# Attention with squared-relu weights on one core: the relu and the mask bound as one VectorE operation on the scores' PSUM banks

## The chip, the cores and the metric

One core of one Trainium2 chip runs the whole program. The metric is the device time of one execution in microseconds (us), the median of the runs. The engines are TensorE (PE in the profile, its weight loads PEld), VectorE (DVE), ScalarE (ACT), GpSimd (POOL), and SyncE (SP), which only issues DMAs here.

## The reference

The block is cross-attention and then a mixture of experts, for 16 batches of 256 tokens and 512 channels, 16 heads of 32. The attention has no exponential:

```
scores = einsum('bqhd,bshd->bhqs', rq, rk) / sqrt(32)
scores = where(mask, -1e32, scores)
t = relu(scores + nbias);  t = t * t
attn = t / (t.sum(-1) + 1e-32)
x = x + (attn @ rv) @ Wo.T            # rq from layernorm(x), rk and rv from the context
x = x + experts(layernorm(x))         # grouped top-k of 16 experts, 4 per token, and a shared expert
```

The mask hides keys beyond a batch's valid length.

## The kernel before

The program has four stages one after the other: stage_attend, stage_route, stage_experts, stage_combine. Only stage_attend is touched. It goes through the 16 batches with every engine's instructions written out in a fixed order (body(i) in each engine's block). Each engine runs its own list in order and waits on semaphores.

Precise products are made of three passes: each operand is split into a high part (rounded to fp32r, copied by ScalarE) and a low part (the difference, by VectorE or GpSimd). So for each source there is a pair of steps: tokens_high and tokens_low, queries_high and queries_low, keys_high and keys_low, output_high (ScalarE) and output_low (GpSimd).

The 16 heads of batch i are taken in four chunks c of four heads. For a chunk, scores(i, c) writes K-by-Q scores for two key tiles (st = 0, 1) to the tile `sc`, four banks that are filled again for the next chunk. Then:

- relu(i, c), ScalarE, line 545: reads the banks, scales, adds the bias, clips at 0, writes probs; two instructions of 128x1024 (counted by the semaphore `positive`). scores(i, c + 1) waits for them.
- apply_mask(i, c), VectorE, line 723: the minimum of probs and `bound` (0 where masked, the largest float elsewhere), both in SBUF; two instructions.
- square(i, c), ScalarE, line 552.
- attend(i, c), TensorE, line 409: weights times values, and the sums; it waits for divide(i, c - 1) too, because all chunks use one bank `av`.
- divide(i, c), VectorE, lines 728 to 733: adds epsilon, takes the reciprocal (1.75 us), multiplies to o_all.

TensorE's order in body(i), with j = i - 1 (whose output projection and gate are finished here) and n = i + 1 (whose projections are made ahead):

scores 0, o_unit(j) twice, transposes(n, 0), scores 1, transposes(n, 1), k_unit(n, 0), attend 0, q_unit(n, 0), scores 2, xn2t_unit(j) twice, attend 1, gate_unit(j), scores 3, q_unit(n, 1), attend 2, k_unit(n, 1), attend 3, v_unit(n) twice.

VectorE's order: apply_mask 0, residual(j), tokens_low(n, 0), apply_mask 1, tokens_low(n, 1), keys_low(n, 0), normalise2(j), divide 0, queries_low(n, 0), moments1(n + 1), apply_mask 2, divide 1, normalise1(n + 1), apply_mask 3, divide 2, queries_low(n, 1), keys_low(n, 1), make_bound(n), divide 3.

ScalarE's order, around relu(i, 3):

```
output_high(i, 1)
if back:
    gate_out(j)
relu(i, 3)
expert_high(nth_half(i) + 1)
square(i, 3)
```

The experts' weights are split in the same stage, as a side job: each half of an expert is loaded to `part`, ScalarE copies the high part (expert_high, line 579), GpSimd subtracts (expert_low, line 296, 128x1536), SyncE stores both. Two halves are done in a batch, a third one at the end of the first two and the last two batches. GpSimd also makes the context's low part (line 290) and the reciprocal deviation rstd (lines 283 and 286), for which normalise1 and normalise2 (line 668) wait. GpSimd's order in body(i): context_low(n), expert_low, inverse_std for j, output_low 0 and 1, inverse_std for i + 2, expert_low, output_low 2 and 3.

Of the kernel before, what the change touches and what calls it, by code (L numbers as in the profile page):

```python
# [24 lines left out]
ALU = mybir.AluOpType  # L25
ACT = mybir.ActivationFunctionType
# [41 lines left out]
def stage_attend(nc, T, keep):  # L68
# [12 lines left out]
    with ExitStack() as ctx:  # L81
        def sb(name, shape, dt=F32):
            return ctx.enter_context(nc.sbuf_tensor(name, shape, dt))

        def sem(name):
# [6 lines left out]
        ones = sb("ones", [P, HEAD_DIM])  # L92
        minus_half = sb("minus_half", [P, ST])
        nbias = sb("nbias_all", [P, 1])
        x_in = sb("x_in", [P, ST, D])
        x_res = sb("x_res", [P, ST, D])
        ctx_in = sb("ctx_in", [P, C, S])
# [45 lines left out]
        w_high, ctx_high, xn_high, q_high, k_high, v_ready, xn2t_ready, gate_ready, o_high, part_high_ready = (  # L143
            sem(n) for n in ("w_high", "ctx_high", "xn_high", "q_high", "k_high", "v_ready", "xn2t_ready",
                             "gate_ready", "o_high", "part_high_ready"))
        positive, probs_ready = sem("positive"), sem("probs_ready")

        w_low, xn_low, stats1, var1, xn_ready, stats2, var2, xn2_ready, x1_ready, bound_ready = (
            sem(n) for n in ("w_low", "xn_low", "stats1", "var1", "xn_ready", "stats2", "var2", "xn2_ready",
# [39 lines left out]
        @block.sync  # L189
        def _(sp):  # L190
            def load(dst, src, free, count, loaded):

                at_least(sp, free, count)
                sp.dma_start(dst, src).then_inc(loaded, 16)

            def load_part(e, h, nth):
                load(part[:], pick(parts, e, h), part_low_ready, nth, part_loaded)

            def store_part(e, h, nth):
                at_least(sp, part_high_ready, nth + 1)  # L200
                sp.dma_start(pick(parts_high, e, h), part_high[:].bitcast(F32)).then_inc(part_stored, 16)
                at_least(sp, part_low_ready, nth + 1)
                sp.dma_start(pick(parts_low, e, h), part_low[:].bitcast(F32)).then_inc(part_stored, 16)

            def store(dst, src, ready, count, stored):
                at_least(sp, ready, count)
                sp.dma_start(dst, src).then_inc(stored, 16)

            def back_stores(j, i):
                store(pick(base_dram, j), x1[:], x1_ready, ST * (j + 1), base_stored)  # L210
                if i is not None:
                    load(x_res[:], pick(tokens, i), x1_ready, ST * i, res_loaded)
                store(pick(xn2_dram, j), xn2[:], xn2_ready, ST * (j + 1), xn2_kept)
                store(pick(T["xn2_t"], j), xn2_t[:], xn2t_ready, ST * (j + 1), xn2t_stored)

            staged = [probs[:, n, :, :, :].rearrange("p t h s -> p (t h s)").rearrange("p (c d) -> p c d", c=C)
                      for n in range(2)]
            load(ctx_in[:], pick(T["ctx_t"], 0), ctx_low, 0, ctx_loaded)
            load(staged[0], T["wk"], w_low, 0, w_loaded[0])
            load(x_in[:], pick(tokens, 0), xn_ready, 0, x_loaded)  # L220
            load(staged[1], T["wq"], w_low, 0, w_loaded[1])
            sp.dma_start(wg[:], T["wg"]).then_inc(consts_loaded, 16)
            sp.dma_start(nbias[:], T["nbias"].rearrange("(a b) -> a b", a=1).to_broadcast([P, 1])).then_inc(consts_loaded, 16)
            load(staged[0], T["wv"], w_low, 1, w_loaded[2])
            load(staged[1], T["wo"], w_low, 2, w_loaded[3])
            load(mask[:], pick(T["mask_t"], 0), bound_ready, 0, mask_loaded)
            load(x_in[:], pick(tokens, 1), xn_ready, ST, x_loaded)
            load(ctx_in[:], pick(T["ctx_t"], 1), ctx_low, 1, ctx_loaded)
            load(x_res[:], pick(tokens, 0), x1_ready, 0, res_loaded)
            load_part(0, 0, 0)  # L230

            def body(i, back=True, ahead2=True, more=True):
                split = [(*half, nth_half(i) + n) for n, half in enumerate(halves(i))]
                if ahead2:
                    load(x_in[:], pick(tokens, i + 2), xn_ready, ST * (i + 2), x_loaded)
                    load(ctx_in[:], pick(T["ctx_t"], i + 2), ctx_low, i + 2, ctx_loaded)
                store_part(*split[0])
                load_part(*split[1])
                if back:
                    back_stores(i - 1, i)  # L240
                else:
                    at_least(sp, bound_ready, ST)
                if more:

                    sp.dma_start(mask[:], pick(T["mask_t"], i + 1)).then_inc(mask_loaded, 16)
                store_part(*split[1])
                for half in split[2:]:
                    load_part(*half)
                    store_part(*half)
                if more:  # L250
                    load_part(i + 1, 0, split[-1][2] + 1)

            body(0, back=False)
            body(1)
            with sp.Fori(2, B - 2) as i:
                body(i)
            body(B - 2, ahead2=False)
            body(B - 1, ahead2=False, more=False)
            back_stores(B - 1, None)
            for e in range(B, HEADS):  # L260
                for h in range(2):
                    load_part(e, h, nth_half(e) + h)
                    store_part(e, h, nth_half(e) + h)
            sp.wait_ge(xn2_kept, 16 * B)
            sp.wait_ge(base_stored, 16 * B)
            sp.wait_ge(xn2t_stored, 16 * B)
            sp.wait_ge(part_stored, 64 * JOBS)
# [66 lines left out]
        def _(pe):  # L334
# [50 lines left out]
            def scores(i, c):  # L385
                at_least(pe, q_ready, 2 * i + c // 2 + 1)
                at_least(pe, k_ready, 2 * i + c // 2 + 1)
                at_least(pe, positive, 8 * i + 2 * c)
                for st in range(ST):
                    tile = slice(st * P, (st + 1) * P)  # L390
                    for k, (left, right) in enumerate(((0, 0), (0, 1), (1, 0))):
# [123 lines left out]
        def _(act):  # L515
# [13 lines left out]
            def queries_high(n, u):  # L529
                at_least(act, q_done, 2 * n + u + 1)  # L530
                at_least(act, scores_ready, 4 * (n - 1) + 2 * (u + 1))
                copy(q_t[:, 0, 2 * u:2 * u + 2, :],
                     psum[:, (2, 0)[u], :].rearrange("p (c s) -> p c s", c=2)).then_inc(q_high, 1)

            def keys_high(n, u):
                at_least(act, k_done, 2 * n + u + 1)
                at_least(act, scores_ready, 4 * (n - 1) + 2 * (u + 1))
                copy(k_t[:, 0, 2 * u:2 * u + 2, :], psum[:, 1, :].rearrange("p (c s) -> p c s", c=2)).then_inc(k_high, 1)

            def relu(i, c):  # L540

                at_least(act, av_ready, 4 * i + c - 1)
                at_least(act, scores_ready, 4 * i + c + 1)
                for st in range(ST):
                    nc.scalar.activation(probs[:, c % 2, st, :, :], sc[:, :, st, :], ACT.Relu,  # L545
                                         bias=nbias[:, 0:1], scale=scale).then_inc(positive, 1)

            def square(i, c):
                for st in range(ST):
                    at_least(act, masked, 8 * i + 2 * c + st + 1)  # L550
                    x = probs[:, c % 2, st, :, :].rearrange("p h s -> p (h s)")
                    nc.scalar.activation(x, x, ACT.Square).then_inc(probs_ready, 1)  # L552

            def v_out(n, t):
                at_least(act, v_done, ST * n + t + 1)
# [24 lines left out]

            def body(i, back=True, more=True):
                j, n = i - 1, i + 1
                relu(i, 0)
                if more:
                    context_high(n)
                square(i, 0)
                expert_high(nth_half(i))
                if more:
                    tokens_high(n, 0)
                relu(i, 1)  # L590
                if more:
                    tokens_high(n, 1)
                square(i, 1)
# [1 line left out]
                    keys_high(n, 0)  # L595
                    queries_high(n, 0)
                output_high(i, 0)
                relu(i, 2)
                if back:
                    xn2t_out(j, 0)  # L600
                    xn2t_out(j, 1)
# [1 line left out]
                output_high(i, 1)  # L603
                if back:
                    gate_out(j)
                relu(i, 3)
                expert_high(nth_half(i) + 1)
                square(i, 3)
                if more:
# [46 lines left out]
        def _(dve):  # L656
# [42 lines left out]
            def make_bound(i):  # L699

                at_least(dve, mask_loaded, 16 * (i + 1))
                at_least(dve, masked, 8 * i)
                big = float(np.finfo(np.float32).max)
                for t in range(ST):
                    nc.vector.tensor_scalar(bound[:, t, :], mask[:, t, :], -big, big, ALU.mult, ALU.add).then_inc(bound_ready, 1)

            def queries_low(n, u):
                at_least(dve, q_high, 2 * n + u + 1)
                nc.vector.tensor_tensor(q_t[:, 1, 2 * u:2 * u + 2, :],
                                        psum[:, (2, 0)[u], :].rearrange("p (c s) -> p c s", c=2),  # L710
                                        q_t[:, 0, 2 * u:2 * u + 2, :].bitcast(F32), ALU.subtract).then_inc(q_ready, 1)

            def keys_low(n, u):
                at_least(dve, k_high, 2 * n + u + 1)
# [1 line left out]
                                        k_t[:, 0, 2 * u:2 * u + 2, :].bitcast(F32), ALU.subtract).then_inc(k_ready, 1)  # L716

            def apply_mask(i, c):
                at_least(dve, bound_ready, ST * (i + 1))
                for st in range(ST):  # L720
                    at_least(dve, positive, 8 * i + 2 * c + st + 1)
                    x = probs[:, c % 2, st, :, :]
                    nc.vector.tensor_tensor(x, x, bound[:, st:st + 1, :].to_broadcast([P, 4, S]), ALU.min).then_inc(masked, 1)  # L723

            def divide(i, c):

# [47 lines left out]
            weight_low(0)  # L774
            moments1(0)
            normalise1(0)
            weight_low(1)
            keys_low(0, 0)
            keys_low(0, 1)
# [948 lines left out]
```

## Time and profile before

| | before |
|---|---|
| median of 3 runs | 1892.04 us (1887.6 to 1892.9) |
| the profiled execution | 1888.05 us, span 1886.4 us |
| TensorE busy | 1677.4 us, 89% of the span |
| VectorE busy | 1150.6 us, 61% |
| ScalarE busy | 694.6 us, 37% |
| GpSimd busy | 713.1 us, 38% |
| mean granted TensorE clock | 0.933 of full speed |

The busy times are of the whole span; the attention stage is its first 757 us, and the durations below are of single instructions in it. Busy time of TensorE counts the modelled ends of pipelined matmuls.

### The profile page before, as it was taken

What the parts mean: (1) busy time and instruction counts of PE and PEld (TensorE: products, weight loads), DVE (VectorE), ACT (ScalarE), POOL (GpSimd) and SP (SyncE); (2) the same over time, 40 slices, a digit from 0 to 9 for tenths busy, and PEclk for the clock granted to TensorE, in tenths of its full rate; (3) what the DMA queues carried; (4) which work ended last, traced back from release to release, by engine and by line L of the source; (5) the groups of instructions that cost most, each with busy time, mean ns of one, the idle gap of its engine ahead of it and who ended that gap; (6) DMA issues with size and microseconds to landing.
All of it is one profiled execution on the core that took longest, in us unless ns stands there. A gap on an engine that the chain in (4) does not pass through costs nothing. (4 is left out here: it accounts for less than half of the span.)

```text
span 1886.4 us, 38985 instructions
## 1 busy us (share of the span) xinstructions
PE 1677.4 (89%) x11908; PEld 1388.2 (74%) x11909; DVE 1150.6 (61%) x1797; ACT 694.6 (37%) x1068; POOL 713.1 (38%) x891
## 2 busy tenths in 40 slices
PE   5889999999999986588949999999999999989992
PEld 4677777777777764478937888888888888868882
DVE  4777777777767764799733444444444444437785
ACT  4556656666556653111102222222222222221110
POOL 1444433344333433069412222222222222217776
PEclk9989999999999996689979999999999999999986
DMA  4555555554554455411135445565554555539987
GB/s 175 179 208 193 194 184 205 181 181 172 201 180 168 173 191 194 186 68 68 56 123 173 173 173 178 190 226 174 178 177 172 174 178 205 205 100 333 309 269 223
DMA packets 104523, 343.85 MB, mean 182 GB/s; under 512 B 12544, under 2 KB 14592, under 8 KB 99072
## 3 DMA queue, kind: packets, MB, share of 16 engines
q1 hardware_dynamic: 77216, 211.87, 31.5%
q0 software_dynamic: 27232, 131.09, 20.7%
q8 instruction: 33, 0.54, 0.1%
q14 instruction: 42, 0.34, 0.1%
HBM read 610.30 MB, written 132.12 MB: 394 GB/s over the span
## 5 line engine op out<-in xcount | busy, mean ns | idle before, releaser
L63 PE MATMUL up_ps<-expert_weights,rows_t 128*128 x1728 | 469.0, 409 | 10.7 <-DMA expert_weights<-weights_low 9.5
L63 PEld LDWEIGHTS up_ps<-expert_weights,rows_t 128*128 128x128 f32 x1728 | 305.5, 190 | 65.7 <-issue 15.0
L723 DVE TENSOR_TENSOR probs<-probs,bound 128x1024 f32<-128x1024 f32 x128 | 186.1, 1494 | 93.0 <-ACT probs L545 93.0
L1364 POOL DMA_INDIRECT rows<-xn_rows,token_of_place x144 | 145.5, 1010 | 223.4 <-PE rows_ps L1400 192.7
L63 PE MATMUL down_ps<-expert_weights,hidden_t 128*128 x864 | 222.3, 392 | 1.0 <-DVE hidden_t L1514 1.0
L63 PEld LDWEIGHTS down_ps<-expert_weights,hidden_t 128*128 128x128 f32 x864 | 158.8, 188 | 41.0 <-issue 1.3
L1595 POOL DMA_INDIRECT picked_rows<-sorted_y,place_of x128 | 145.8, 1139 | 71.9 <-issue 37.8
L296 POOL TENSOR_TENSOR expert_part_low<-expert_part,expert_part_high 128x1536 fp32r<-128x1536 f32 x36 | 143.0, 3971 | 70.9 <-ACT expert_part_high L579 70.9
L1470 ACT CAST rows_t<-rows_ps 128x512 fp32r<-128x512 f32 x144 | 84.5, 587 | 220.4 <-PE rows_ps L1400 220.3
L1510 DVE TENSOR_TENSOR hidden<-up_ps,silu_g 128x256 f32<-128x256 f32 x144 | 61.2, 425 | 156.2 <-ACT silu_g L1480 156.2
L301 POOL TENSOR_TENSOR o_t<-o_all,o_t 128x256 fp32r<-128x256 f32 x64 | 47.1, 735 | 280.9 <-ACT o_t L574 280.5
L552 ACT ACTIVATE probs<-probs 128x1024 f32<-128x1024 f32 x128 | 133.8, 1062 | 45.2 <-DVE probs L723 42.7
L1520 DVE COPY result<-down_ps 128x512 f32<-128x512 f32 x144 | 99.6, 692 | 76.9 <-PE down_ps L63 76.9
L545 ACT ACTIVATE probs<-attend_scores,nbias_all 128x1024 f32<-128x1024 f32 x128 | 135.7, 1112 | 10.6 <-PE attend_scores L394 10.2
L1504 DVE TENSOR_TENSOR rows_t<-rows_ps,rows_t 128x512 fp32r<-128x512 f32 x144 | 99.6, 692 | 59.9 <-ACT rows_t L1470 59.9
L63 PE MATMUL attend_banks<-xn_t,wq 128*128 128x256 f32 x768 | 118.8, 322 | 18.4 <-DVE xn_t L683 18.4
L63 PEld LDWEIGHTS attend_banks<-xn_t,wq 128*128 128x128 f32 x768 | 112.6, 229 | 28.6 <-DVE xn_t L683 16.8
L1514 DVE TENSOR_TENSOR hidden_t<-hid_ps,hidden_t 128x256 fp32r<-128x256 f32 x144 | 61.1, 425 | 112.4 <-ACT hidden_t L1475 112.4
L1091 POOL TENSOR_SCALAR lane_hot<-lanes,lane_of 128x128 bf16<-128x128 f32 x128 | 97.9, 783 | 55.9 <-DVE block_of L1217 55.9
L63 PE MATMUL shared_up_ps<-shared_tokens_split,shared_weights 128*128 128x256 f32 x768 | 96.2, 288 | 24.6 <-DMA shared_weights<-weights_low 22.3
L63 PE MATMUL attend_banks<-ctx_t,wk 128*128 128x256 f32 x768 | 103.7, 294 | 14.3 <-DVE wk L771 11.3
L1480 ACT ACTIVATE silu_g<-up_ps 128x256 f32<-128x256 f32 x144 | 55.3, 384 | 159.4 <-PE up_ps L63 159.4
(188 smaller groups left out, 2779.7 us busy)
## 6 DMA issues: line engine op xcount, KB each, us to landing
expert_weights<-weights_high POOLq DMA_DIRECT2D x144, 1536.0 KB
expert_weights<-weights_low POOLq DMA_DIRECT2D x144, 1536.0 KB
sorted_y<-result SPq DMA_DIRECT2D x144, 256.0 KB, 2.0
expert_part<-in_w_experts SPq DMA_DIRECT2D x36, 768.0 KB, 6.4
weights_high<-expert_part_high SPq DMA_DIRECT2D x36, 768.0 KB, 3.3
weights_low<-expert_part_low SPq DMA_DIRECT2D x36, 768.0 KB, 4.0
ctx_in<-in_ctx_t SPq DMA_DIRECT2D x16, 512.0 KB, 4.0
x_in<-in_x SPq DMA_DIRECT2D x16, 512.0 KB, 5.9
```

The lines of the kernel that those rows point to most:

```text
L63: instruction = nc.tensor.matmul(out, left, right, start=(first and n == 0 and k == 0), stop=(last and n == len(pairs) - 1 and k == 2))
L296: nc.gpsimd.tensor_tensor(part_low[:], part[:], part_high[:].bitcast(F32), ALU.subtract).then_inc(part_low_ready, 1)
L545: nc.scalar.activation(probs[:, c % 2, st, :, :], sc[:, :, st, :], ACT.Relu, bias=nbias[:, 0:1], scale=scale).then_inc(positive, 1)
L552: nc.scalar.activation(x, x, ACT.Square).then_inc(probs_ready, 1)
L723: nc.vector.tensor_tensor(x, x, bound[:, st:st + 1, :].to_broadcast([P, 4, S]), ALU.min).then_inc(masked, 1)
L1091: nc.gpsimd.tensor_scalar(lane_hot[:, n % RING, :], lanes[:], lane_of[:, n // NT, n % NT:n % NT + 1], None, ALU.is_equal).then_inc(lane_ho ...
L1364: pool.indirect_dma_start(rows[:, b % 4, :], None, xn2_rows, bass.IndirectOffsetOnAxis(ap=plan["token"][:, b:b + 1], axis=0), bounds_check ...
L1470: nc.scalar.copy(rows_t[:, s, 0, :], rows_ps[:, s, :]).then_inc(rows_high, 1)
L1504: nc.vector.tensor_tensor(rows_t[:, s, 1, :], rows_ps[:, s, :], rows_t[:, s, 0, :].bitcast(F32), ALU.subtract).then_inc(rows_ready, 1)
L1510: nc.vector.tensor_tensor(hidden[:, s, :], up_ps[:, s, F:2 * F], silu_g[:, s, :], ALU.mult).then_inc(hidden_ready, 1)
L1520: nc.vector.tensor_copy(result[:, turn, :], down_ps[:, turn % 2, :]).then_inc(result_ready, 1)
L1595: pool.indirect_dma_start(picked[:, s, k, :], None, T["sorted_y"], bass.IndirectOffsetOnAxis(ap=plan["place"][:, k, t:t + 1], axis=0), bou ...
```

## The change

The relu leaves ScalarE. VectorE reads the scores' banks itself and makes max(score, -bias), then the minimum with a bound from which the bias has been taken, and the square on ScalarE adds the bias: square(min(max(s, -b), bound - b) + b). The scale of 1/sqrt(32) moves into the copy that makes the high part of q, and into the low part. scores(i, c) now waits for the mask operation instead of the relu. make_bound becomes two operations on the whole tile, the second waiting for the first. The negated bias is made once, ahead of the batches.

```
-                at_least(pe, positive, 8 * i + 2 * c)
+                at_least(pe, masked, 8 * i + 2 * c)
...
-                copy(q_t[:, 0, 2 * u:2 * u + 2, :],
-                     psum[:, (2, 0)[u], :].rearrange("p (c s) -> p c s", c=2)).then_inc(q_high, 1)
+                nc.scalar.activation(q_t[:, 0, 2 * u:2 * u + 2, :],
+                                     psum[:, (2, 0)[u], :].rearrange("p (c s) -> p c s", c=2), ACT.Copy,
+                                     scale=scale).then_inc(q_high, 1)
...
-            def relu(i, c):
-
-                at_least(act, av_ready, 4 * i + c - 1)
-                at_least(act, scores_ready, 4 * i + c + 1)
-                for st in range(ST):
-                    nc.scalar.activation(probs[:, c % 2, st, :, :], sc[:, :, st, :], ACT.Relu,
-                                         bias=nbias[:, 0:1], scale=scale).then_inc(positive, 1)
...
-                    nc.scalar.activation(x, x, ACT.Square).then_inc(probs_ready, 1)
+                    nc.scalar.activation(x, x, ACT.Square, bias=nbias[:, 0:1]).then_inc(probs_ready, 1)
...
                 j, n = i - 1, i + 1
-                relu(i, 0)
...
-                relu(i, 1)
...
-                relu(i, 2)
...
-                relu(i, 3)
                 expert_high(nth_half(i) + 1)
                 square(i, 3)
...
-                for t in range(ST):
-                    nc.vector.tensor_scalar(bound[:, t, :], mask[:, t, :], -big, big, ALU.mult, ALU.add).then_inc(bound_ready, 1)
+                nc.vector.tensor_scalar(bound[:], mask[:], -big, big, ALU.mult, ALU.add).then_inc(open_ready, 1)
+                at_least(dve, open_ready, i + 1)
+                nc.vector.tensor_scalar(bound[:], bound[:], minus_nbias[:, 0:1], None, ALU.add).then_inc(bound_ready, 1)
...
-                nc.vector.tensor_tensor(q_t[:, 1, 2 * u:2 * u + 2, :],
-                                        psum[:, (2, 0)[u], :].rearrange("p (c s) -> p c s", c=2),
-                                        q_t[:, 0, 2 * u:2 * u + 2, :].bitcast(F32), ALU.subtract).then_inc(q_ready, 1)
+                nc.vector.scalar_tensor_tensor(out=q_t[:, 1, 2 * u:2 * u + 2, :],
+                                               in0=psum[:, (2, 0)[u], :].rearrange("p (c s) -> p c s", c=2), scalar=scale,
+                                               in1=q_t[:, 0, 2 * u:2 * u + 2, :].bitcast(F32), op0=ALU.mult,
+                                               op1=ALU.subtract).then_inc(q_ready, 1)
...
             def apply_mask(i, c):
-                at_least(dve, bound_ready, ST * (i + 1))
+                at_least(dve, bound_ready, i + 1)
+                at_least(dve, av_ready, 4 * i + c - 1)
+                at_least(dve, scores_ready, 4 * i + c + 1)
                 for st in range(ST):
-                    at_least(dve, positive, 8 * i + 2 * c + st + 1)
-                    x = probs[:, c % 2, st, :, :]
-                    nc.vector.tensor_tensor(x, x, bound[:, st:st + 1, :].to_broadcast([P, 4, S]), ALU.min).then_inc(masked, 1)
+                    nc.vector.scalar_tensor_tensor(out=probs[:, c % 2, st, :, :], in0=sc[:, :, st, :],
+                                                   scalar=minus_nbias[:, 0:1],
+                                                   in1=bound[:, st:st + 1, :].to_broadcast([P, 4, S]), op0=ALU.max,
+                                                   op1=ALU.min).then_inc(masked, 1)
...
+            dve.wait_ge(consts_loaded, 16 * 2)
+            nc.vector.tensor_scalar(minus_nbias[:], nbias[:], -1.0, None, ALU.mult).then_inc(limit_made, 1)
+            dve.wait_ge(limit_made, 1)
```

## Rows read from the trace of the kernel before

**Rows 1.** Windows, 384 to 428 us: PE, PEld, DVE, ACT, POOL busy (instructions), clock, DMA.

```profile
384.00:428.00 44.00, 41.59 (x403) 33.82 (x402) 31.16 (x46) 26.79 (x34) 18.29 (x12) 0.92 0.52 180
```

**Rows 2.** Timeline of TensorE: start us, us, what, [idle before and its releaser].

```profile
178.12 0.98 PE L394 MATMUL attend_scores<-q_t,k_t 32*128 32x256 f32 x24
...
308.12 0.98 PE L394 MATMUL attend_scores<-q_t,k_t 32*128 32x256 f32 x24
...
333.51 2.99 PE L63 MATMUL attend_banks<-xn_t,wq 128*128 128x256 f32 x24
...
342.33 1.07 PE L409 MATMUL attend_av<-probs,v_nat 128*32 128x256 f32 x16 [0.94 <-DVE o_all L733]
...
349.90 0.98 PE L394 MATMUL attend_scores<-q_t,k_t 32*128 32x256 f32 x24
...
692.56 0.98 PE L394 MATMUL attend_scores<-q_t,k_t 32*128 32x256 f32 x24
```

**Rows 3.** Timeline of TensorE in batch 8.

```profile
414.88 2.11 PE L452 MATMUL attend_banks<-wg,xn_t 128*128 128x16 f32 x16 [1.48 <-ACT xn_t L563]
...
418.51 5.27 PE L63 MATMUL attend_banks<-xn_t,wq 128*128 128x256 f32 x24
```

**Rows 4.** Windows of 2 us, TensorE: us, busy (instructions), granted clock, DMA, GB/s.

```profile
418.00:420.00 2.00, 2.00 (x19) 0.50 0.00 0
```

**Rows 5.** Timeline of VectorE in batch 6.

```profile
317.65 3.72 DVE L723 TENSOR_TENSOR probs<-probs,bound 128x1024 f32<-128x1024 f32 x2
...
329.23 2.33 DVE L723 TENSOR_TENSOR probs<-probs,bound 128x1024 f32<-128x1024 f32 x2
...
336.42 1.01 DVE L668 TENSOR_SCALAR xn<-x_in,mean_var,rstd 128x512 f32<-128x512 f32 x2 [2.28 <-POOL rstd L286]
```

**Rows 6.** Timeline of batch 1: GpSimd, VectorE, ScalarE, TensorE.

```profile
83.38 3.52 POOL L296 TENSOR_TENSOR expert_part_low<-expert_part,expert_part_high 128x1536 fp32r<-128x1536 f32 x1 [3.08 <-ACT expert_part_high L579]
86.86 3.36 POOL L290 TENSOR_TENSOR ctx_t<-ctx_in,ctx_t 128x1024 fp32r<-128x1024 f32 x1
...
84.42 6.88 DVE L723 TENSOR_TENSOR probs<-probs,bound 128x1024 f32<-128x1024 f32 x2 [6.09 <-ACT probs L545]
...
96.39 4.18 DVE L723 TENSOR_TENSOR probs<-probs,bound 128x1024 f32<-128x1024 f32 x2 [0.39 <-ACT probs L545]
...
93.32 1.47 ACT L579 CAST expert_part_high<-expert_part 128x1536 fp32r<-128x1536 f32 x1 [0.93 <-DMA expert_part<-in_w_experts]
...
101.33 4.49 PE L63 MATMUL attend_banks<-xn_t,wq 128*128 128x256 f32 x24 [2.41 <-DVE xn_t L683]
```

**Rows 7.** Timeline of batch 8, 418 to 424 us, all engines but TensorE.

```profile
418.34 0.40 ACT L574 CAST o_t<-o_all 128x256 fp32r<-128x256 f32 x1 [1.52 <-DVE o_all L733]
...
418.73 2.12 ACT L545 ACTIVATE probs<-attend_scores,nbias_all 128x1024 f32<-128x1024 f32 x2
...
419.79 0.69 POOL L286 TENSOR_TENSOR rstd<-var_eps,minus_half 128x2 f32<-128x2 f32 x1
420.58 1.00 DVE L668 TENSOR_SCALAR xn<-x_in,mean_var,rstd 128x512 f32<-128x512 f32 x2 [2.27 <-POOL rstd L286]
420.74 1.48 ACT L579 CAST expert_part_high<-expert_part 128x1536 fp32r<-128x1536 f32 x1
...
422.38 4.82 POOL L296 TENSOR_TENSOR expert_part_low<-expert_part,expert_part_high 128x1536 fp32r<-128x1536 f32 x1 [1.91 <-ACT expert_part_high L579]
```

**Rows 8.** Groups of VectorE by line and shape after 760 us: busy us, mean ns, idle before.

```profile
L1504 DVE TENSOR_TENSOR rows_t<-rows_ps,rows_t 128x512 fp32r<-128x512 f32 x144 | 99.6, 692 | 59.9 <-ACT rows_t L1470 59.9
...
L1648 DVE SCALAR_TENSOR_TENSOR shared_last_base<-picked_rows,weight_of,shared_last_base 128x512 f32<-128x512 f32 x64 | 48.1, 752 | 9.7 <-DMA picked_rows<-sorted_y,place_of 7.6
...
L1209 DVE TENSOR_SCALAR picked<-expert_rank 128x512 f32<-128x512 f32 x4 | 1.7, 427 | 0.1
```

**Rows 9.** Timeline of TensorE in batch 15.

```profile
707.59 1.65 PE L394 MATMUL attend_scores<-q_t,k_t 32*128 32x256 f32 x24 [4.07 <-ACT probs L545]
```

More of the change, by code:

```diff
@@ L94, in stage_attend @@
         nbias = sb("nbias_all", [P, 1])
+        minus_nbias = sb("minus_nbias", [P, 1])
         x_in = sb("x_in", [P, ST, D])
@@ L145, in stage_attend @@
                              "gate_ready", "o_high", "part_high_ready"))
-        positive, probs_ready = sem("positive"), sem("probs_ready")
+        limit_made, open_ready, probs_ready = sem("limit_made"), sem("open_ready"), sem("probs_ready")
         w_low, xn_low, stats1, var1, xn_ready, stats2, var2, xn2_ready, x1_ready, bound_ready = (
@@ L241, in body @@
                 else:
-                    at_least(sp, bound_ready, ST)
+                    at_least(sp, bound_ready, 1)
                 if more:
```

## The prediction

> **What bounds the kernel now.** I read first the page's slices, which split the span into attention (to about 757 us), routing, experts and the combining gather; only attention is touched. Then the busy time in one stretch of 44 us, about one batch [rows 1]: TensorE is busy 41.59, VectorE 31.16, ScalarE 26.79. TensorE sets the pace, with some 2.4 us idle. ScalarE, which the change relieves, is not the bound, so I costed dependences, not busy time.
>
> Next the TensorE timeline [rows 2]. Batch 3 begins with its first scores at 178.12 and batch 15 at 692.56: 514.44 us for twelve, 42.87 each. Batch 6 is the plain one: 308.12 to 349.90 is 41.78. There attend(6,3) waits 0.94 us for VectorE's o_all, starts at 342.33, and the next batch comes 7.57 later. So in that batch VectorE's queue ends the iteration.
>
> In other batches the clock takes more. In batch 8 the gate waits 1.48 us for ScalarE's copy of xn2_t; then q_unit(9,1) takes 5.27 us where batch 6 has 2.99 [rows 2, 3]. The windows show a granted clock of 0.50 at 418 to 420 us [rows 4]: the 1.2 GHz level, after the wait and the 16-column gate matmuls.
>
> Then VectorE's timeline of batch 6, in us from 308.12 [rows 5]. The mask pair of chunk 1 runs from 9.53 to 13.25 (3.72 us for two), that of chunk 2 from 21.11 to 23.44 (2.33), normalise1 starts at 28.30 and attend(6,3) at 34.21. From the end of pair 2 the rest (divide 1, the wait for GpSimd's rstd, normalise1, mask pair 3, divide 2) takes 34.21 - 23.44 = 10.77 us.
>
> **Why pair 1 is slow.** In batch 1 the first pair starts at 84.42 and takes 6.88 us [rows 6]. GpSimd runs the expert subtraction at 83.38 for 3.52 us, to 86.90, and the context subtraction from 86.86, to 90.22. VectorE stood until 86.90, did one tile, gave way, stood until 90.22, did the other. So a VectorE operation with two tiles in SBUF waits out a whole GpSimd operation.
>
> **The change, step by step.**
>
> Removed: eight ScalarE relus a batch, a pair of which takes 2.12 us [rows 7]. ScalarE comes earlier to all that was queued behind them. The gate's wait of 1.48 should go, since xn2_t's copies no longer stand behind relu(i,2).
>
> The new operation has one input in PSUM. Its price: 512 elements cost 692 ns as tensor_tensor and 752 as scalar_tensor_tensor with a pointer scalar [rows 8]; I add those 60 ns. The pair of 2.33 becomes about 2.48, that of pair 3 likewise, so +0.15 each. Lower bound nothing added; upper bound twice the 752-ns row, 1504 ns, which makes a pair about 2.9 and adds 0.4 more to each of the three pairs on the chain, 1.2 us a batch and 19 in all. I take 0.15, since rows with one PSUM input cost what SBUF ones do (the 692 of [rows 8] has one).
>
> Chunk 1: with PSUM on one side I expect no standing for GpSimd: 3.72 becomes 2.50, -1.22. What follows (token, key and query differences, divide 0, moments) moves with it. Pair 2 and pair 3 add 0.15 each. So pair 2 ends at 22.4, and attend(i,3) would start at 34.21 - 1.22 + 0.30 = 33.3, the batch would take 40.9. apply_mask now waits for the scores itself; behind it on VectorE stand the residual, the token differences and the divides, which came after the mask before as well. Scores wait on VectorE instead of ScalarE: scores(i,3) may start only at 22.4, where TensorE, free of the gate's wait, comes at about 21.8. That wait of 0.6 costs nothing, as attend(i,3) waits anyway.
>
> The other edits. The scaled q copy stays one pass over 512 elements on ScalarE, covered while scores run. The q difference with an immediate costs 0 to 0.06, one on the chain; I take 0. The square's bias replaces a constant: 0. make_bound becomes two dependent operations on 512 elements, the nearest row 427 ns [rows 8], so about 0.95 us where one pair of half that size stood, 0.5 more; it lies before divide 3, whose result is wanted only after 5.8 us of v matmuls. Uncovered it would be 8 us in all. The negated bias is one tiny operation in the start. No DMA is added or moved past another; SP waits for the same events.
>
> **What comes earlier and should not.** After output_high(i,1), ScalarE ran gate_out, relu(i,3) and only then expert_high. In batch 8 [rows 7], output_high starts at 418.34, the relu pair at 418.73, expert_high at 420.74, and GpSimd's expert subtraction 1.64 later, at 422.38. rstd runs 419.79 to 420.48 and normalise1 starts at 420.58, 2.24 after output_high. With the relus gone expert_high starts at +0.39; its subtraction may start at +2.03 and GpSimd is free for it at +2.14. normalise1 comes at +2.24. GpSimd now starts its 3.52 us just ahead of it, or between its two operations.
>
> Is normalise1 held by that? It never met this subtraction before. It moves 512 elements from SBUF to SBUF at two scalars per partition in a pair of 1.00 us, and the nearest plain tensor_scalar takes 427 ns for 512 elements where other operations take 692 [rows 7, 8]: two elements at a time. I take it that this needs the second way into SBUF too, and is held as the mask was. Bounds: 0 to the full operation. By the whole one: it starts at 27.25 in the batch's time, GpSimd runs about 27.1 to 30.6, normalise1 ends at 31.55 instead of 28.25: 3.3 us later, all of it on the chain to attend(i,3), which starts at 36.6; the batch takes 44.2. TensorE is free of k_unit at about 31.2 and stands some 5 us.
>
> The Trainium skill, page "SBUF — State Buffer", section "Who interferes with whom", says that VectorE with at most one SBUF input outside its two-port modes does not contend with GpSimd, while a two-port mode does, and that the first to issue keeps the shared ports for the whole instruction; by that both my -1.22 and my +3.3 stand. The trace agrees for two SBUF inputs (6.88 us above); for tensor_scalar against a long GpSimd operation no row shows it.
>
> **Clock.** A stand of 2.41 us made the next q_unit 4.49 instead of 2.99, 1.5 lost [rows 6, 2]; batch 8's q_unit alone lost 2.3, its neighbours some 0.8 more. After 5 us I take 2.0 (1.5 to 3.1), paid in attend and v_unit, where nothing hides it.
>
> **The sum.** Batches 3 to 13: 11 x (44.2 + 2.0 - 42.87) = +36.6. Batch 14 has no normalise1: 40.9 + 0.3 - 42.87 = -1.7. Batches 0 to 2: the second pair took 4.18 [rows 6], so 1.7 goes, and 0.2 with ScalarE's relu in front of it (not more: in batch 1 tokens_high stands behind expert_high, which waits for its DMA until 93.32), less nothing on a chain that adds 3.3 and 2.0: 3 x 3.4 = +10.2. Batch 15: TensorE stood 4.07 us for a relu queued behind an expert copy [rows 9]; I take -3.4. Together +41.7 on a profiled time of 1888.05 (span 1886.4). The runs' median is 4.0 above it, so I forecast 1892.0 + 41.7 = 1934.
>
> **Rivals.**
> 1. normalise1 isn't held, or GpSimd comes over 1 us later than I count. For: no row shows this pair held; my margin is tenths of a microsecond. Against: the held masks, the two-at-a-time rate. Twelve batches at 40.9 + 0.3 save 1.67 each, 20.0; batches 0 to 2 save 1.9 each; the last 3.4: -29.1, 1863. It decides when the subtraction starts after normalise1's last operation has begun, +2.7 on the scale above.
> 2. It is held but the clock stays up (as where the 0.94 us wait left no mark): 14 x 2.0 less, +13.7, 1906. With 3.1 instead of 2.0 it is 1949.
> 3. The new operation is held too, or costs 1504 ns. Held: chunk 1 gains nothing, 1.4 x 15 = 21 more than forecast; slow: 19 more: about 1954. Against it: q and token differences with one PSUM input cost their plain time.
> 4. The gains and the hold cancel: a partial hold of some 1.5 us, 12 x (42.7 - 42.87) and the ends, about 1890.
>
> **The numbers.** Forecast (held, clock falls) 0.50, rival 1 0.26, rival 2 0.12, rival 3 0.05, rival 4 0.07. A measurement of this kernel can tell 0.3%, 5.7 us, from no change. Slower: 0.50 + 0.12 + 0.05 = 0.67; same 0.07; faster 0.26. The range, 1860 to 1952, takes in rival 1's time and the forecast with the upper clock price; the forecast's own is 1905 to 1952.
>
> **What would show it.** ScalarE without L545's relus, and no wait of TensorE's gate for xn_t. VectorE's mask operation near 1.28 us with no long ones. normalise1 (x_in) at over 3 us for a pair, or waiting behind GpSimd's expert_low that starts within 0.2 us of it. attend(i,3) waiting 4 to 5.5 us for o_all, followed by v matmuls at the low clock; a batch of 46 us. If normalise1's pair still takes 1.00, I am wrong and batches near 41 us follow. If masks still stretch, rival 3.

## The result, and the profile after

| | before | after |
|---|---|---|
| median | 1892.02 us (1887.6 to 1892.9, 4 runs) | 1925.64 us (1923.25 to 1926.35, 4 runs) |
| the profiled execution | 1888.05 us, span 1886.4 us | 1925.13 us, span 1923.5 us |
| mean granted TensorE clock | 0.933 | 0.928 |

The ratio of after to before is 1.0181, with a 95% interval of 1.0158 to 1.0204: the change costs 33.6 us.

First the page's busy times after, and from its costliest groups the new mask operation, the square, the attention products and the expert subtraction (line, engine, what, count | busy us, mean ns | idle before, releaser):

```profile
PE 1685.4 (88%) x11908; PEld 1380.6 (72%) x11909; DVE 1172.5 (61%) x1798; ACT 581.6 (30%) x940; POOL 662.9 (34%) x891
...
L715 DVE SCALAR_TENSOR_TENSOR probs<-attend_scores,minus_nbias,bound 128x1024 f32<-128x1024 f32 x128 | 158.0, 1275 | 67.4 <-PE attend_scores L395 67.4
L546 ACT ACTIVATE probs<-probs,nbias_all 128x1024 f32<-128x1024 f32 x128 | 146.6, 1150 | 142.8 <-DVE probs L715 140.4
...
L410 PE MATMUL attend_av<-probs,v_nat 128*32 128x256 f32 x1024 | 80.7, 440 | 64.2 <-DVE o_all L728 64.1
L297 POOL TENSOR_TENSOR expert_part_low<-expert_part,expert_part_high 128x1536 fp32r<-128x1536 f32 x36 | 125.4, 3483 | 58.2 <-ACT expert_part_high L573 58.2
```

ScalarE lost 113 us of work (694.6 to 581.6) and GpSimd 50 us (713.1 to 662.9). 17.6 of those 50 are the expert subtractions, 143.0 us before and 125.4 after: beside the masks some of them took longer, as the 4.82 of [rows 7]. VectorE's busy time rose by 22, time in which normalise1 is held included. No engine but TensorE is near its limit, and the kernel is slower: busy times do not explain this result. The attention products do: TensorE stood 64.1 us ahead of them for VectorE's o_all, where it had stood 13.7.

Next the waits of the stretch from 190 to 690 us, about batches 3 to 13 (engine, what waited, for what: us in total, times, longest). The first row is from the kernel before, the two others from the changed one:

```profile
PE attend_banks L452 <- ACT xn_t L563: 17.8, 12, 1.5
...
DVE probs L715 <- PE attend_scores L395: 49.1, 11, 5.1
PE attend_av L410 <- DVE o_all L728: 47.3, 11, 5.0
```

Eleven waits of TensorE, one a batch, 47.3 us. The gate's wait for xn_t is gone.

The window that answers to [rows 1], 384 to 430 us (busy and instructions of PE, PEld, DVE, ACT, POOL; clock, DMA):

```profile
384.00:430.00 46.00, 40.68 (x398) 31.42 (x397) 33.07 (x44) 19.60 (x26) 13.88 (x11) 0.93 0.47 167
```

TensorE has 5.3 us idle in the window where it had 2.4. Its timeline around batch 7 shows where; these rows answer to those of [rows 2, 3]:

```profile
188.02 0.98 PE L395 MATMUL attend_scores<-q_t,k_t 32*128 32x256 f32 x24
...
363.55 1.93 PE L410 MATMUL attend_av<-probs,v_nat 128*32 128x256 f32 x16 [3.50 <-DVE o_all L728]
...
372.83 0.98 PE L395 MATMUL attend_scores<-q_t,k_t 32*128 32x256 f32 x24
...
393.00 1.96 PE L453 MATMUL attend_banks<-wg,xn_t 128*128 128x16 f32 x16
395.31 0.98 PE L395 MATMUL attend_scores<-q_t,k_t 32*128 32x256 f32 x24 [0.35 <-DVE probs L715]
...
409.20 1.93 PE L410 MATMUL attend_av<-probs,v_nat 128*32 128x256 f32 x16 [4.97 <-DVE o_all L728]
...
412.77 6.74 PE L63 MATMUL attend_banks<-wv,ctx_t 128*128 128x512 f32 x24
419.45 0.98 PE L395 MATMUL attend_scores<-q_t,k_t 32*128 32x256 f32 x24
...
695.96 0.98 PE L395 MATMUL attend_scores<-q_t,k_t 32*128 32x256 f32 x24
...
734.50 0.98 PE L395 MATMUL attend_scores<-q_t,k_t 32*128 32x256 f32 x24
```

The gate (393.00) starts with no wait, scores 3 waits only 0.35 for the mask pair, and attend(7,3) stands 4.97. Its first products then take 1.93 instead of 1.07, and from its start to the next batch 419.45 - 409.20 = 10.25 us pass, where batch 6 before had 7.57. Attend(6,3) starts at the same point of its batch (363.55 - 327.18 = 36.37 us in), but TensorE comes to it later and stands only 3.50: it ran at the low clock behind the gate, where its q_unit took 4.07, against 3.10 in batch 7. The eleven batches from 188.02 to 695.96 take 46.18 each; the same eleven before took 42.92.

What holds o_all is on the timelines of ScalarE, GpSimd and VectorE of the same batch, the partners of [rows 7]:

```profile
397.87 0.41 ACT L568 CAST o_t<-o_all 128x256 fp32r<-128x256 f32 x1 [1.43 <-DVE o_all L728]
398.25 1.48 ACT L573 CAST expert_part_high<-expert_part 128x1536 fp32r<-128x1536 f32 x1
...
399.32 0.69 POOL L287 TENSOR_TENSOR rstd<-var_eps,minus_half 128x2 f32<-128x2 f32 x1
399.97 3.48 POOL L297 TENSOR_TENSOR expert_part_low<-expert_part,expert_part_high 128x1536 fp32r<-128x1536 f32 x1
...
400.12 4.07 DVE L658 TENSOR_SCALAR xn<-x_in,mean_var,rstd 128x512 f32<-128x512 f32 x2 [2.29 <-POOL rstd L287]
404.11 2.46 DVE L715 SCALAR_TENSOR_TENSOR probs<-attend_scores,minus_nbias,bound 128x1024 f32<-128x1024 f32 x2
```

expert_high starts 0.38 after output_high, where [rows 7] have 2.40. The subtraction starts at +2.10, right behind rstd, and normalise1 at +2.25, 0.15 later. Its pair takes 4.07 where it took 1.00; the subtraction keeps its 3.48. So VectorE stood 3.07 us. The mask pair 3 behind it takes 2.46, as forecast.

Last the clock, from 2-us windows of TensorE across the stand (us, busy, granted clock, DMA share, GB/s):

```profile
404.00:406.00 2.00, 0.23 (x2) 1.00 0.97 344
406.00:408.00 2.00, 0.00 (x0) 0.97 0.96 307
408.00:410.00 2.00, 0.80 (x8) 0.50 0.95 366
```

TensorE does almost nothing from 404 to 408, and from 408 on the clock is at its 1.2 GHz level, 0.50.

### The profile page after: what moved, and what is told of

Read it like the earlier page. It is cut to its first block and busy times, and to the rows that moved or that the text cites. A ratio compares the mean times of both kernels' runs of the same rounds, so it can differ in the third digit from the quotient of the medians.

```text
span 1923.5 us, 38761 instructions
## 1 busy us (share of the span) xinstructions
PE 1685.4 (88%) x11908; PEld 1380.6 (72%) x11909; DVE 1172.5 (61%) x1798; ACT 581.6 (30%) x940; POOL 662.9 (34%) x891
## 5 line engine op out<-in xcount | busy, mean ns | idle before, releaser
L715 DVE SCALAR_TENSOR_TENSOR probs<-attend_scores,minus_nbias,bound 128x1024 f32<-128x1024 f32 x128 | 158.0, 1275 | 67.4 <-PE attend_scores L395 67.4
L546 ACT ACTIVATE probs<-probs,nbias_all 128x1024 f32<-128x1024 f32 x128 | 146.6, 1150 | 142.8 <-DVE probs L715 140.4
L63 PEld LDWEIGHTS down_ps<-expert_weights,hidden_t 128*128 128x128 f32 x864 | 158.9, 188 | 40.9 <-issue 1.3
L297 POOL TENSOR_TENSOR expert_part_low<-expert_part,expert_part_high 128x1536 fp32r<-128x1536 f32 x36 | 125.4, 3483 | 58.2 <-ACT expert_part_high L573 58.2
L410 PE MATMUL attend_av<-probs,v_nat 128*32 128x256 f32 x1024 | 80.7, 440 | 64.2 <-DVE o_all L728 64.1
L63 PE MATMUL attend_banks<-xn_t,wq 128*128 128x256 f32 x768 | 110.3, 306 | 14.2 <-DVE xn_t L673 14.2
L63 PEld LDWEIGHTS attend_banks<-xn_t,wq 128*128 128x128 f32 x768 | 104.1, 210 | 23.1 <-issue 16.8
L725 DVE RECIPROCAL rec<-den 128x256 f32<-128x256 f32 x64 | 112.2, 1753 | 2.2
```

The lines of the kernel that those rows point to most:

```text
L63: instruction = nc.tensor.matmul(out, left, right, start=(first and n == 0 and k == 0), stop=(last and n == len(pairs) - 1 and k == 2))
L297: nc.gpsimd.tensor_tensor(part_low[:], part[:], part_high[:].bitcast(F32), ALU.subtract).then_inc(part_low_ready, 1)
L410: last = nc.tensor.matmul(av[32 * j:32 * j + 32, what, :], left, probs[:, c % 2, st, j, :], start=(st == 0), stop=(st == ST - 1), tile_pos ...
L546: nc.scalar.activation(x, x, ACT.Square, bias=nbias[:, 0:1]).then_inc(probs_ready, 1)
L715: nc.vector.scalar_tensor_tensor(out=probs[:, c % 2, st, :, :], in0=sc[:, :, st, :], scalar=minus_nbias[:, 0:1], in1=bound[:, st:st + 1, : ...
L725: nc.vector.reciprocal(rec[:], den[:]).then_inc(rec_ready, 1)
```

## The experiments

The cause put forward: normalise1 is held by the subtraction, which the missing relu let come early, and the stand then costs clock. Rivals: the wait has another source, or the new operation itself is dear. Ratios are to the kernel before on the same chip.

### The subtraction behind normalise1

```
+                if next2:
+                    at_least(pool, xn_ready, ST * (i + 3))
                 expert_low(nth_half(i) + 1)
```

> The changed kernel, with one wait added on GpSimd: the second expert subtraction of a batch starts only when normalise1 is done. My theory (normalise1 is held by that subtraction): normalise1's pair is back at 1.0 us, attend(i,3) starts near 33.3 us of a batch instead of 37 to 38, a batch takes about 41.2 instead of 46.2, and the time is about 1858 us, faster than both kernels. Rival (the new operation on the banks, or the order of ScalarE, costs the time): the pair may be short, but a batch stays above 45 us and the time above 1918 us.

Measured: 1854.72 us (1853.67 to 1855.31), ratio 0.981 [0.9785, 0.9835]. VectorE, GpSimd and TensorE in batch 7 of this kernel:

```profile
406.65 1.01 DVE L660 TENSOR_SCALAR xn<-x_in,mean_var,rstd 128x512 f32<-128x512 f32 x2 [2.28 <-POOL rstd L287]
407.57 2.47 DVE L717 SCALAR_TENSOR_TENSOR probs<-attend_scores,minus_nbias,bound 128x1024 f32<-128x1024 f32 x2
...
407.99 3.52 POOL L297 TENSOR_TENSOR expert_part_low<-expert_part,expert_part_high 128x1536 fp32r<-128x1536 f32 x1 [1.44 <-DVE xn L660]
...
379.38 0.98 PE L397 MATMUL attend_scores<-q_t,k_t 32*128 32x256 f32 x24
...
412.68 1.07 PE L412 MATMUL attend_av<-probs,v_nat 128*32 128x256 f32 x16 [0.42 <-DVE o_all L730]
...
420.33 0.99 PE L397 MATMUL attend_scores<-q_t,k_t 32*128 32x256 f32 x24
```

One wait, which puts the subtraction behind normalise1, takes 70.9 us off the changed kernel. The pair is back at 1.01, the batch is 40.95, the clock stays up behind attend. The subtraction now runs beside the mask pair, and neither is longer (3.52, 2.47): the new operation, with one input in SBUF, isn't held. With that order kept, the change is a gain of 1.9% over the kernel before.

The Trainium skill, page "SBUF — State Buffer", section "Who interferes with whom", states both halves of this: one SBUF input outside the two-port modes doesn't contend with GpSimd, while tensor_scalar can enter a two-port mode and then blocks or is blocked. Both agree here, with 2.47 us beside GpSimd and 4.07 against 1.01. That it was this mode is inferred from the rate; no run forced the operation out of it.

### The copy alone, put first in the kernel before

```
-                relu(i, 3)
                 expert_high(nth_half(i) + 1)
+                relu(i, 3)
```

> The kernel before, relus and all, with one swap on ScalarE: expert_high ahead of relu(i,3). My theory (the hold needs only the early copy, not the new operation): GpSimd's subtraction comes about 2 us earlier, normalise1's pair takes over 4 us, attend(i,3) waits some 3.3 us more and the clock falls: 4.0 to 4.5 us in each of 14 batches, about 1950 us. Rival (the new operation is what makes it slow): the swap costs at most the 1.5 us of the copy on ScalarE, hidden, and the time stays at 1892 us.

Measured: 1934.7 us (1932.9 to 1938.75), ratio 1.0237 [1.0207, 1.0267]. ScalarE, GpSimd, VectorE and TensorE of one batch:

```profile
396.22 1.48 ACT L579 CAST expert_part_high<-expert_part 128x1536 fp32r<-128x1536 f32 x1
...
397.93 3.50 POOL L296 TENSOR_TENSOR expert_part_low<-expert_part,expert_part_high 128x1536 fp32r<-128x1536 f32 x1
...
398.08 4.09 DVE L668 TENSOR_SCALAR xn<-x_in,mean_var,rstd 128x512 f32<-128x512 f32 x2 [2.28 <-POOL rstd L286]
...
407.08 1.07 PE L409 MATMUL attend_av<-probs,v_nat 128*32 128x256 f32 x16 [2.47 <-DVE o_all L733]
```

The swap of two steps, with no new operation, makes the same hold (4.09) and a loss of 44.6 us against the kernel before: the order is the cause. That ScalarE's relu(i, 3) comes a copy later is not what costs it: the relus end at 399.72, and mask pair 3 starts only at 402.10, right behind normalise1. The forecast was 15 us too high. It had the clock fall behind the stand, but here TensorE stood less than in the changed kernel (2.47 in this batch, 4.01 in one other of batches 3 to 13), and behind 2.47 the clock stays up: attend takes 1.07, and the next batch comes 414.66 - 407.08 = 7.58 later.

### Work in TensorE's stand

Fourteen matmuls of 128x512 into a bank that is free at that point, for nobody's use, between k_unit(n, 1) and attend(i, 3); they wait for the gate's and q's readers of the bank.

```
                     k_unit(n, 1)
+                    at_least(pe, gate_ready, n - 1)
+                    at_least(pe, q_ready, 2 * n + 1)
+                    for _ in range(FILL):
+                        nc.tensor.matmul(psum[:, 2, :], ctx_t[:, 0, 0, 0:P], wv[:, 0, 0, :], start=True, stop=True)
                 attend(i, 3)
```

> The changed kernel with 14 matmuls of 128x512 (results overwritten, never read) between k_unit(n,1) and attend(i,3), about 3.4 us of work in TensorE's stand of 3.5 to 5.0 us. It leaves the hold and takes away the idle time. My theory (the stand costs its length and then 1.7 to 2.7 us of the 1.2 GHz level in attend and v_unit): the hold stays, the v matmuls run at the high level, a batch is about 2.2 us shorter, 14 batches about 30 us less, batch 14 some 3 us more; about 1899 us. Rival (the clock after the stand costs nothing on the path): no gain, 1926 to 1930 us.

Measured: 1901.68 us (1898.26 to 1902.84), ratio 1.006 [1.0041, 1.008]. VectorE and TensorE of one batch:

```profile
429.25 4.08 DVE L663 TENSOR_SCALAR xn<-x_in,mean_var,rstd 128x512 f32<-128x512 f32 x2 [2.29 <-POOL rstd L288]
...
433.18 3.42 PE L490 MATMUL attend_banks<-wv,ctx_t 128*128 128x512 f32 x14
...
438.34 1.07 PE L411 MATMUL attend_av<-probs,v_nat 128*32 128x256 f32 x16 [1.74 <-DVE o_all L733]
```

The hold is unchanged (4.08), yet the kernel is 24 us faster than the changed one, by doing more. A wait is left (1.74 here, about 0.2 in others), attend takes 1.07, and 7.67 us lead from it to the next batch. The mean granted clock is 0.946, against 0.928. Batches are 44.03. So the clock cost 46.18 - 44.03 = 2.15 a batch, and the rest of the difference to the unheld kernel, 44.03 - 40.95 = 3.08, is the hold itself.

### normalise1 at the end, with and without the new operation

VectorE's normalise1(n + 1) is moved behind divide(i, 3), off the chain to o_all. First in the changed kernel, then the same move in the kernel before.

```
                 divide(i, 1)
-                if more2:
-                    normalise1(n + 1)
                 apply_mask(i, 3)
...
                 divide(i, 3)
+                if more2:
+                    normalise1(n + 1)
```

> The changed kernel with normalise1 moved on VectorE from between divide 1 and mask pair 3 to behind divide 3. It takes the hold away and also the wait for rstd (2.3 us) and normalise1 itself (1.0 us) from the chain to attend(i,3). Theory: a batch becomes TensorE's own, 38.5 to 39.5 us, as batch 14, which has no normalise1, shows with 38.5; about 1829 us. Rival (the wait for rstd only moves, to the transposes of the next batch or to the next loads): a batch near 41 and about 1858 us, no better than with the added wait.

> The kernel before with normalise1 moved behind divide 3 on VectorE. Theory: its waits for xn_t (0.7 us), o_all (0.3) and the gate (1.5) and the clock falls after them stay, since they come from the relu's place in ScalarE's queue and from the held mask pair; only the wait of 0.9 us goes. A batch of 41 to 43 us, 1870 to 1890 us, so that the new operation is worth some 35 us beside it. Rival (the move alone is the gain): within 10 us of the moved new kernel's 1842 us.

Measured: with the change 1842.35 us (1840.07 to 1844.65), ratio 0.9751 [0.9723, 0.9778]; without it 1885.66 us (1883.35 to 1886.82, 10 runs), ratio 0.9986 [0.9969, 1.0002]. The move alone brings nothing that can be told from no change; under the new operation it brings 83 us. Beside the same order, the new operation is worth 1885.66 - 1842.35 = 43 us. (The two were timed on different chips, but the ratios, 0.9986 and 0.9751, give 2.35%, or 44 us.) Without the new operation, TensorE's longest waits in total from 100 to 690 us are these:

```profile
PE attend_banks L452 <- ACT xn_t L563: 18.4, 14, 1.5
...
PE attend_banks L63 <- DVE xn_t L683: 13.2, 14, 2.9
```

The first is the gate's, for ScalarE's copies behind the relus. The second is for VectorE's token difference, which stands behind the mask pair of chunk 1; beside a GpSimd subtraction that pair still takes 3.71. So the old relu and the old mask keep both waits up, whatever the place of normalise1.

The changed kernel missed its expectation by 13 us. Its TensorE timeline says where:

```profile
471.07 1.28 PE L395 MATMUL attend_scores<-q_t,k_t 32*128 32x256 f32 x24 [0.35 <-DVE probs L715]
472.28 4.30 PE L63 MATMUL attend_banks<-xn_t,wq 128*128 128x256 f32 x24
```

Of batches 3 to 13 four take 38.97 and seven about 40.48: in the longer ones the clock is low behind the gate, and q_unit takes 4.3 to 4.6 instead of 3.10 (in this one scores 3 takes 1.28 too). The wait of 0.35 stands ahead of scores 3 in batches of both kinds.

### The moments later too

In addition VectorE's moments1(n + 1) goes behind apply_mask(i, 2), so that scores(i, 3) needn't wait 0.35.

```
+                apply_mask(i, 2)
                 if more2:
                     moments1(n + 1)
-                apply_mask(i, 2)
                 divide(i, 1)
```

> The changed kernel with normalise1 behind divide 3, and also moments1(n+1) behind mask pair 2 instead of ahead of it. The moved kernel's batches alternate between 39.0 and 40.5 us; TensorE waits 0.35 us for mask pair 2 at scores 3. Theory (the wait and the clock fall of 1.5 us after it come together): the wait goes and all batches take 38.6 us, about 1830 us. Rival (the fall comes from the gate's 16-column matmuls, not from the wait): only 0.35 us a batch goes, about 1838 us.

Measured: 1827.47 us (1824.94 to 1831.64), ratio 0.9686 [0.9655, 0.9716], the fastest of all, 3.1% under the kernel before. TensorE at the gate in two batches:

```profile
458.45 1.96 PE L453 MATMUL attend_banks<-wg,xn_t 128*128 128x16 f32 x16
460.33 0.98 PE L395 MATMUL attend_scores<-q_t,k_t 32*128 32x256 f32 x24
461.25 3.10 PE L63 MATMUL attend_banks<-xn_t,wq 128*128 128x256 f32 x24
...
496.99 1.96 PE L453 MATMUL attend_banks<-wg,xn_t 128*128 128x16 f32 x16
498.87 0.98 PE L395 MATMUL attend_scores<-q_t,k_t 32*128 32x256 f32 x24
499.79 4.63 PE L63 MATMUL attend_banks<-xn_t,wq 128*128 128x256 f32 x24
```

The granted clock of TensorE in windows of 2 us, in the first and in the second of them (us, busy, granted clock, DMA share, GB/s):

```profile
460.00:462.00 2.00, 2.00 (x34) 1.00 0.09 26
...
500.00:502.00 2.00, 2.00 (x12) 0.58 0.00 0
```

The wait is gone. Of batches 3 to 13 seven take 38.54, but four still take about 40.06: the clock falls behind the gate's 16-column matmuls though TensorE waited for nothing. So the time is the forecast's and its reason was half right: the fall doesn't need the wait. It came in four batches instead of seven; with one trace of each kernel it isn't shown that the wait made the other three. What picks the batch stays open.

### The two small suspects

The square without its bias (it leaves the bias out of the squared value; the bias of this data is zero), and the subtraction as two operations of 768 columns.

```
-                    nc.scalar.activation(x, x, ACT.Square, bias=nbias[:, 0:1]).then_inc(probs_ready, 1)
+                    nc.scalar.activation(x, x, ACT.Square).then_inc(probs_ready, 1)
```

> The changed kernel without the bias in the square; it leaves the bias out where the data has zeros for it. The square takes 1150 ns with the bias and took 1062 without. Theory (ScalarE has slack, the square of chunk 3 ends before divide 2): 1062 ns again, and the time moves by less than 4 us, 1922 to 1927 us. Rival (the square is on the path): two of 88 ns in each of 48 chunks or more, 8 us or more less.

```
-                nc.gpsimd.tensor_tensor(part_low[:], part[:], part_high[:].bitcast(F32),
+                cut = HALF // 2
+                nc.gpsimd.tensor_tensor(part_low[:, :cut], part[:, :cut], part_high[:, :cut].bitcast(F32), ALU.subtract)
+                nc.gpsimd.tensor_tensor(part_low[:, cut:], part[:, cut:], part_high[:, cut:].bitcast(F32),
                                         ALU.subtract).then_inc(part_low_ready, 1)
```

> The changed kernel with each expert subtraction on GpSimd as two operations of 128x768 instead of one of 128x1536. My theory (VectorE is held until the one GpSimd operation under way ends, and gets in between two): normalise1's pair takes some 2.4 us instead of 4.07, a batch is 1.6 us shorter and the clock's loss smaller, some 43.5 to 44.5 us, about 1895 to 1905 us. Rival (the two share the way into SBUF for as long as GpSimd has work): the pair stays at 4.0 us or longer and the time at 1925 us.

Measured: the plain square 1923.78 us (1921.24 to 1927.8), ratio 1.0197 [1.0165, 1.0229]. The view by source line (ns, shortest, median, longest) shows its operations shorter, and the time is that of the changed kernel: the bias costs about 90 ns an operation (1150 with it, 1057 here and 1062 in the kernel before), off the path. The Trainium skill, page "ScalarE: Activation LUTs", section "What ACT_TABLE_LOAD costs", gives about 93 ns for an operand of one value per partition; the traces agree.

```profile
L546 ACT ACTIVATE probs<-probs x128: 1039/1057/1069, 44.3 to 764.2; 128x1024 f32<-128x1024 f32 x128
```

The subtraction in halves: 1922.73 us (1921.41 to 1927.42), ratio 1.0196 [1.0166, 1.0227]. I had expected a hold of half the length; the rival's time, that of the changed kernel, is what came. GpSimd and VectorE of one batch, then normalise1's line by source:

```profile
399.11 1.83 POOL L298 TENSOR_TENSOR expert_part_low<-expert_part,expert_part_high 128x768 fp32r<-128x768 f32 x1
...
400.90 2.02 POOL L299 TENSOR_TENSOR expert_part_low<-expert_part,expert_part_high 128x768 fp32r<-128x768 f32 x1
...
399.26 3.94 DVE L660 TENSOR_SCALAR xn<-x_in,mean_var,rstd 128x512 f32<-128x512 f32 x2 [2.28 <-POOL rstd L287]
...
L660 DVE TENSOR_SCALAR xn<-x_in,mean_var,rstd x32: 542/1970/2067, 13.8 to 677.5; 128x512 f32<-128x512 f32 x32
```

The pair still takes 3.94. Both of normalise1's operations are now about 1970 ns, where the changed kernel had one held up to 3621 and one of 544. The reading that fits: the first waits out the first half, then runs; the second half gets in before VectorE's second operation, which waits in its turn (the pair ends at 403.20, 0.28 behind the second half). No run tells this from other ways of sharing. The shorter operation didn't help here, with a second one queued behind it.

## Why the prediction came out as it did

**The chain that was forecast is the one the trace shows, from the copy to attend(i,3).** expert_high at +0.38 (forecast 0.39), the subtraction at +2.10 (2.14), normalise1 at +2.25 (2.24), a hold of 3.1 (3.3). attend(7,3) starts 409.20 - 372.83 = 36.37 us into the batch (36.6), TensorE stands 4.97 or 3.5 in turn, where some 5 was forecast for all: that the clock would still fall behind the gate in every second batch, and take 1.5 us off the stand, was not foreseen. The first experiment takes the hold away by its order alone, the second makes it by the order alone.

**The new operation's price held.** 1275 ns a tile, a pair 2.46 (2.48), and none held by GpSimd. The gate's wait is gone, and the new one of scores 3 is 0.35 (0.6), which cost nothing while attend waited anyway, but something once it didn't.

**The clock.** 2.0 was taken, between 1.5 and 3.1. From attend to the next batch it is 10.25 in the batches with 4.97 of standing and 372.83 - 363.55 = 9.28 in those with 3.50, against 7.57: 2.7 and 1.7, 2.2 in the mean, and 2.15 by the filled stand. The plain batch of 44.2 + 2.0 came out at 46.18. That it fits so well is in part luck: the hold was put 0.2 too high and the clock as much too low. And the row from which the clock's price was scaled, 1.5 lost behind a stand of 2.41, doesn't hold for every such stand: behind the 2.47 in the kernel with the copy put first nothing was lost.

**Where the sum missed.** It gave +41.7; the medians differ by 33.6, the profiled executions by 37.1. By terms, on the two traces:

| term | forecast | measured |
|---|---|---|
| batches 3 to 13 | +36.6 | 11 x (46.18 - 42.92) = +35.9 |
| batch 14 | -1.7 | 38.54 - 42.29 = -3.75 |
| batches 0 to 2 | +10.2 | 43.34, 51.47, 51.33 for 40.82, 48.56, 48.32: +8.4 |
| batch 15, to its last gate | -3.4 | 790.10 - 734.50 = 55.60 for 60.83: -5.2 |
| start | 0 | +1.5 |

- Batch 14 was mis-sized by 2.1: it has no normalise1, so the wait for rstd and the pair, 3.3 us, aren't on VectorE's chain either, which the forecast left in. What is left is the 38.54 of the shorter batches with the moments moved.
- Batch 15 gained 1.8 more than the one stand that was counted. Where the rest came from stays open.
- Batches 0 to 2 lost less; of their gains and clock costs only the sum was measured.
- The start's 1.5 us was not forecast: k_unit(0, 1) takes 4.61 instead of 3.07 at the low clock, before any relu or mask has run. It starts behind a wait of 1.77 where there were 1.49; whether that moved the clock stays open.
- The square's bias was costed at 0; it is about 90 ns, and the plain square shows that this changes no time.

**The rivals.** Rival 1's condition was produced in the first experiment: with no hold its batches of 40.9 came out at 40.95, and the time at 1854.7, against the 1863 given. Rival 2, held with the clock up, was nearly produced in the filled stand: 1901.7 against 1906. Rival 3 fell: the operation is neither held nor dear. Rival 4 fell: the hold was whole.

## What to carry to other kernels

When work leaves an engine, everything queued behind it comes earlier: look up for each such step what it starts, and what that meets. Here a copy that came 2 us earlier let a 3.5 us GpSimd subtraction in ahead of a 1 us VectorE pair on the chain, and turned a gain of 1.9% into a loss of 1.8%; one wait, or moving that pair off the chain, gave the gain back. And a stand of TensorE can be paid twice, once as itself and again in clock (1.7 us behind 3.5, 2.7 behind 5.0, nothing behind 2.47), so that matmuls for nobody's use could buy 24 us.

## What the runs showed of the hardware

- A held pair hardly gets shorter when the other engine's operation is cut in two: 3.94 against 4.07 us, with each of its operations at about 1970 ns, as if the two engines took turns.
- The statistics, which read one tile in SBUF, are not held by the same subtraction: in the changed kernel a pair beside it takes 1.29 us, as does one at 784.14 us with GpSimd idle.

```profile
426.98 1.29 DVE L649 BATCH_NORM_STATS2 stats<-x 128x6 f32<-128x512 f32 x2
...
425.68 3.50 POOL L297 TENSOR_TENSOR expert_part_low<-expert_part,expert_part_high 128x1536 fp32r<-128x1536 f32 x1 [2.11 <-ACT expert_part_high L573]
```

- The clock can fall with TensorE waiting for nothing: after the gate's 16-column matmuls q_unit took 4.63 instead of 3.10 in some batches and not in others, at a granted clock of 0.58 against 1.00.
